# A feed-forward stage with two ternary products, recast as one pipeline over 128 row tiles

**Profiler page.** The page is one execution under the profiler, slowest core; times in us unless marked ns, Lnnn a source line. Parts: engine busy times, 40 slices in busy tenths (PEclk is TensorE's granted clock), DMA queues, the critical chain, the costliest instruction groups (busy, mean ns, idle before and its releaser), DMA issues. The chain is left out here.

```text
span 2501.7 us, 35649 instructions
## 1 busy us (share of the span) xinstructions
PE 1988.6 (79%) x13832; PEld 1119.9 (45%) x13832; DVE 1680.6 (67%) x2624; ACT 1008.4 (40%) x1514; POOL 583.8 (23%) x520
## 2 busy tenths in 40 slices
PE   2699989989975799999999478888873567777786
PEld 2365655556643344444444255555552223333332
DVE  6566666666556644444443677777766799999997
ACT  2233333333324433323333233433435756666672
POOL 0122122221110011110100011111110355556562
PEclk9999999999996799999999789999997889999997
DMA  7000000000101100000000300000000000000000
GB/s 272 1 1 1 1 1 1 1 1 1 68 1 70 43 0 0 0 0 0 0 0 1 119 1 1 1 1 1 1 1 34 1 1 17 17 17 17 17 17 34
DMA packets 22261, 47.76 MB, mean 19 GB/s; under 512 B 4465, under 2 KB 4593, under 8 KB 20721
## 3 DMA queue, kind: packets, MB, share of 16 engines
q1 hardware_dynamic: 22144, 46.10, 5.0%
HBM read 37.71 MB, written 8.39 MB: 18 GB/s over the span
## 5 line engine op out<-in xcount | busy, mean ns | idle before, releaser
L604 PE MATMUL psum<-w_mem,work_mem 128*128 128x512 f16 x1152 | 285.1, 406 | 64.9 <-DVE work_mem L745 61.0
L792 POOL TENSOR_TENSOR work_mem<-work_mem 128x616 f32<-128x616 f32 x128 | 155.8, 1217 | 759.5 <-DVE work_mem L698 759.5
L666 ACT ACTIVATE work_mem<-psum 77x1024 f16<-77x1024 f32 x128 | 130.6, 1020 | 380.7 <-PE psum L572 380.7
L522 PE MATMUL psum<-work_mem,w_mem 128*128 128x512 f16 x1152 | 263.1, 379 | 9.9 <-DVE work_mem L730 8.2
L1481 PE MATMUL psum<-work_mem,w_mem 128*128 128x512 f16 x1024 | 252.2, 398 | 7.0 <-DVE work_mem L1647 5.7
L1126 PE MATMUL psum<-w_mem,work_mem 128*128 128x512 f16 x1024 | 232.0, 389 | 17.1 <-DVE work_mem L1187 17.1
L1112 PE MATMUL psum<-work_mem,w_mem 128*128 128x512 f16 x1024 | 241.9, 379 | 0.0
L1469 PE MATMUL psum<-w_mem 128*128 128x512 f16 x512 | 139.7, 399 | 110.0 <-DVE w_mem L1617 97.8
L703 DVE TENSOR_TENSOR work_mem<-psum,work_mem 77x1024 f16<-77x1024 f32 x128 | 155.8, 1217 | 86.7 <-ACT work_mem L666 86.2
L604 PEld LDWEIGHTS psum<-w_mem,work_mem 128*128 128x128 f16 x1152 | 115.5, 103 | 215.7 <-DVE work_mem L745 70.1
L1711 POOL TENSOR_TENSOR work_mem<-work_mem 128x512 f32<-128x512 f32 x120 | 165.1, 1401 | 120.0 <-DVE work_mem L1610 120.0
(11 more groups left out here) (231 smaller groups left out, 3620.9 us busy)
## 6 DMA issues: line engine op xcount, KB each, us to landing
x_sb<-in_x SPq DMA_DIRECT2D x8, 1024.0 KB, 14.3
out_x<-x_sb SPq DMA_DIRECT2D x8, 1024.0 KB, 4.3
w_mem<-in_w_fc SPq DMA_DIRECT2D x1, 4096.0 KB, 14.7
work_mem<-in_w_proj SPq DMA_DIRECT2D x1, 4096.0 KB, 12.7
work_mem<-in_w2T SPq DMA_DIRECT2D x4, 1024.0 KB, 10.4
work_mem<-in_L_wkv SPq DMA_DIRECT2D x1, 3072.0 KB, 14.0
w_mem<-in_w1T SPq DMA_DIRECT2D x3, 1024.0 KB, 6.9
work_mem<-in_L_wq SPq DMA_DIRECT2D x1, 2048.0 KB, 7.6
```

The source lines that it names most:

```text
L522: last = pe.matmul(psum[:, bank(p), :], wq[:, wi, k, j * P:(j + 1) * P], xT[:, xi, k, :], start=(n == 0), stop=(n == 3 * KC - 1))
L604: last = pe.matmul(psum[:, bank(p), :], oT[:, t % 2, oi, c, :], wo[:, wi, c, :], start=(n == 0), stop=(n == 3 * OC - 1))
L666: act.activation(eT[0:NKEY, g0 % 2, 0].rearrange("p h n -> p (h n)"), psum[0:NKEY, 2:4, :].rearrange("p a n -> p (a n)"), ACT.Copy).then_i ...
L792: pool.tensor_tensor(e[:, g0 % 2], e[:, g0 % 2], mx[:, g0 % 2].unsqueeze(2).to_broadcast([P, 8, NKEY]), ALU.subtract).then_inc(less, 1)
```

**Starting point.**

- median of 3 runs: 2506.23 us (2500.69 to 2508.79)
- profiled execution: 2503.45 us, span 2501.7 us
- whole span, busy: PE 79%, DVE 67%, ACT 40%, POOL 23%
- 2200 to 2300 us, busy: DVE 94.74, PE 77.11, ACT 60.91, POOL 54.83 us; granted clock 0.97
- last stage: first product of it at 1960.45 us; last addition to x ends about 2497 us
- ScalarE, 1,024 columns (L666, another stage): 1,020 ns
- VectorE, 1,024 columns (L703, another stage): 1,217 ns

**Computes.**

```python
def act_quant(x):
    scale = 127.0 / jnp.clip(jnp.max(jnp.abs(x), axis=-1, keepdims=True), 1e-05)
    return jnp.clip(jnp.round(x * scale), -128, 127) / scale

def weight_quant(w):
    scale = 1.0 / jnp.clip(jnp.mean(jnp.abs(w)), 1e-05)
    return jnp.clip(jnp.round(w * scale), -1, 1) / scale
...
h = bit_linear(x, w1)                      # 512 -> 2048
h = depthwise_conv1d(h.transpose(0, 2, 1), conv_w, conv_b)   # 3 taps along the sequence
h = h.transpose(0, 2, 1)
h = jax.nn.silu(h)
return bit_linear(h, w2)                   # 2048 -> 512
...
x = x + _L1_ffn_ref(_layernorm(x, axis=-1), L1_ffn_w1, L1_ffn_conv_w, L1_ffn_conv_b, L1_ffn_w2)
```

**Modification.** All eight sequences are unrolled as one list of steps, one step for each of the 128 hidden tiles, and each piece of work of a sequence has a step number. The turned x has two buffers. It is turned in f32, the high half is copied from the bank by ScalarE and the low half subtracted from the bank by VectorE. Normalising goes to GpSimd. The first product has a ring of three banks instead of four, the second has four banks, so that each tile of h is used for all four row tiles at once; one bank is left for the turns, the maxima and the spread. SiLU and Abs take two tiles at once, and so does the maximum. y is a ring of 18 tiles. The rounding is one addition on ScalarE over two tiles, in f32, of a constant that leaves 1536 plus the integer in the low 16 bits as an f16; TensorE reads every other half word, and a product with the column sums of w2 takes the 1536 out. These column sums are made once, by 16 products behind the preparation of the weights. For the last sequence VectorE scales every other tile. In the diff what the functions above show as removed is mostly left out.

```diff
+HALF_ONES = 1536.0
+ROUND16 = ROUND + 0x6600
...
+                act.wait_ge(col_done, 1)
+                act.activation(colsum, psum[:, 0, :], ACT.Copy).then_inc(col_stored, 1)
+
+            def tensor(pe):
+                pe.wait_ge(rounded, 1)
+                for m in range(MH):
+                    last = pe.matmul(psum[:, 0, :], ones16, w2[:, m, :], start=(m == 0), stop=(m == MH - 1))
+                last.then_inc(col_done, 1)
...
+                pool.memset(ones16, 1.0).then_inc(steps16, 1)
+                pool.memset(minus12, -HALF_ONES / P).then_inc(steps16, 1)
+                pool.memset(round16, ROUND16).then_inc(steps16, 1)
...
+                dve.memset(holder16, 0.0).then_inc(rounded, 1)
+                dve.wait_ge(col_stored, 1)
...
+            z16 = s.cut([MH, SEQ, 2], F16)
+            s.at = 0
+            z = s.cut([MH, SEQ], F32)
+            xn = s.cut([NT, DM], F32)
+            YR, YC, FB, OB, MISC = 18, 6, 3, 3, 7
+            y = s.cut([YR, SEQ], F32)
+            yc = s.cut([YC, SEQ], F32)
+            ab = s.cut([2, SEQ], F32)
...
+            xT = sw.cut([2, 2, KC, SEQ], F16)
+            amax = sw.cut([2, SEQ], F32)
...
+            ho = sw.cut([2, NT], F32)
+            lb = sw.cut([SEQ], F32)
+            s_b, diag_s = sp.cut([SEQ], F32), sp.cut([NT, P], F32)
...
+            NP, LAST = MH // 2, NSEQ - 1
+
+            by_pool = [0, 1, 2, 3, 6, 10, 14]
+            STATS, RSTD, TILES, SCALE, DEQ, TURN = 4, 5, 6, 10, 11, 11
+            silu_at = [2 * p + 3 for p in range(NP)]
+            max_at = [2 * p + 4 for p in range(NP)]
+            HSCALE, SPREAD = MH + 2, MH + 3
+            f_at = [MH + 4 + 3 * r // 4 for r in range(MH)]
+            g_at = [f_at[2 * i + 1] + 1 for i in range(NP)]
+            s_at = [g_at[r // 2] + 1 + r % 2 for r in range(MH)]
+            ADD = s_at[MH - 1] + 1
+            STEPS = LAST * MH + ADD + 2
...
+            c_order, c_at = [], {}
+            for g in range(NSEQ * MH + 1):
+                if 1 <= g and (g - 1) % MH not in by_pool:
+                    c_order.append(g - 1)
+                if g < NSEQ * MH and g % MH in by_pool:
+                    c_order.append(g)
+            for i, r in enumerate(c_order):
+                c_at[r] = i
...
+            f_pool = [(b, r) for b in range(NSEQ) for r in range(MH) if b < LAST or r % 2]
+            f_dve = [(LAST, r) for r in range(0, MH, 2)]
...
+            def normalise(eng, seq, t):
+
+                norm.wait_rstd(eng, seq)
+                if seq:
+                    eng.wait_ge(misc_done, START + use_at["x", seq - 1, t] + 1)
+                eng.tensor_scalar(xn[:, t, :], x_sb[:, seq * NT + t, :], norm.mv[:, t, 0:1],
                                   norm.rstd[:, t:t + 1], ALU.subtract, ALU.mult).then_inc(normed, 1)
...
+                def turn_x(seq, t):
+                    u = use_at["x", seq, t]
+                    if u:
+                        pe.wait_ge(misc_free, START + u)
+                    pe.wait_ge(xd_done, START + seq * NT + t + 1)
+                    for k in range(KC):
+                        last = pe.transpose(psum[:, MISC, k * P:(k + 1) * P], xn[:, t, k * P:(k + 1) * P], id32[:])
                     last.then_inc(misc_done, 1)
...
+                def first(g):
+                    b, m = row_of(g)
+                    if m == 0:
+                        pe.wait_ge(misc_free, START + use_at["x", b, NT - 1] + 1)
+                    if g >= FB:
+                        pe.wait_ge(conv3, START + c_at[g - FB] + 1)
+                    for n in range(2 * KC):
+                        last = pe.matmul(psum[:, g % FB, :], w["w1"][:, n % KC, m * P:(m + 1) * P],
+                                         xT[:, b % 2, n // KC, n % KC, :], start=(n == 0), stop=(n == 2 * KC - 1))
+                    last.then_inc(fc_done, 1)
+
+                def second(b, m):
+                    if m == 0 and b:
+                        pe.wait_ge(out_free, START + b * NT)
+                    pe.wait_ge(hq_done, START + b * NP + m // 2 + 1)
+                    for t in range(NT):
+                        to = psum[:, OB + t, :]
+                        if m == 0:
+                            pe.matmul(to, w["minus12"], w["colsum"], start=True, stop=False)
+                        last = pe.matmul(to, z16[:, m, t * P:(t + 1) * P, 0], w["w2"][:, m, :], start=False,
+                                         stop=(m == MH - 1))
                         if m == MH - 1:
...
+                    for b, _ in rows(g, [SPREAD]):
+                        spread(b)
+                    for b, m in rows(g, s_at):
+                        second(b, m)
+                    if g // MH < LAST and TURN <= g % MH < TURN + NT:
+                        turn_x(g // MH + 1, g % MH - TURN)
 
...
+                def store_x(seq, t):
+                    act.wait_ge(misc_done, START + use_at["x", seq, t] + 1)
+                    if seq >= 2:
+                        act.wait_ge(fc_done, START + (seq - 1) * MH)
+                    act.activation(xT[:, seq % 2, 0, :, t * P:(t + 1) * P],
+                                   psum[:, MISC, :].rearrange("p (k n) -> p k n", k=KC), ACT.Copy).then_inc(x_hi, 1)
+
+                def middle(g):
+                    b, m = row_of(g)
+                    act.wait_ge(fc_done, START + g + 1)
+                    if g >= YC:
+                        act.wait_ge(silu, START + (g - YC) // 2 + 1)
+                    act.activation(yc[:, g % YC, :], psum[:, g % FB, :], ACT.Identity,
+                                   bias=cb[:, m:m + 1], scale=cw[:, m, 1:2]).then_inc(conv1, 1)
+                    if g in pool_rows:
+                        i = pool_rows.index(g)
+                        if i:
+                            act.wait_ge(added, START + i)
+                        act.activation(lb[:, 0:SEQ - 1], psum[:, g % FB, 0:SEQ - 1], ACT.Copy,
+                                       scale=cw[:, m, 0:1]).then_inc(left, 1)
+
+                def activate(b, p):
+                    r = b * MH + 2 * p
+                    for i in (r, r + 1):
+                        wait_convolved(act, i)
+                        if i >= YR:
+                            wait_scaled(act, *divmod(i - YR, MH))
+                    act.activation(y[:, r % YR:r % YR + 2, :], yc[:, r % YC:r % YC + 2, :], ACT.Silu).then_inc(silu, 1)
+
+                def absolute(b, p):
+                    r = b * MH + 2 * p
+                    act.wait_ge(silu, START + r // 2 + 1)
+                    if p == 0:
+                        if b:
+                            act.wait_ge(misc_done, START + use_at["max", b - 1] + 1)
+                        to = amax
+                    else:
+                        if p >= 2:
+                            act.wait_ge(maxed, START + b * NP + p - 1)
+                        to = ab
+                    act.activation(to, y[:, r % YR:r % YR + 2, :], ACT.Abs).then_inc(absd, 1)
+
+                def round_y(b, i):
+                    for r in (2 * i, 2 * i + 1):
+                        wait_scaled(act, b, r)
+                    act.activation(z[:, 2 * i:2 * i + 2, :], z[:, 2 * i:2 * i + 2, :], ACT.Identity,
+                                   bias=w["round16"]).then_inc(hq_done, 1)
...
                 round_up(0)
                 for t in range(NT):
...
+                    store_x(0, t)
+                for g in range(STEPS):
+                    if g < NSEQ * MH:
+                        middle(g)
+                    for b, p in rows(g, silu_at):
+                        activate(b, p)
+                    for b, i in rows(g, g_at):
+                        round_y(b, i)
+                    for b, p in rows(g, silu_at):
+                        absolute(b, p)
+                    if g // MH < LAST:
+                        if g % MH == SCALE:
+                            round_up(g // MH + 1)
+                        if TURN <= g % MH < TURN + NT:
+                            store_x(g // MH + 1, g % MH - TURN)
...
+                def store_x_lo(seq, t):
+                    dve.wait_ge(x_hi, START + seq * NT + t + 1)
+                    dve.tensor_tensor(xT[:, seq % 2, 1, :, t * P:(t + 1) * P],
+                                      psum[:, MISC, :].rearrange("p (k n) -> p k n", k=KC),
+                                      xT[:, seq % 2, 0, :, t * P:(t + 1) * P], ALU.subtract).then_inc(misc_free, 1)
...
+                def left_tap(g):
+                    dve.wait_ge(conv1, START + g + 1)
+                    c = yc[:, g % YC, 1:SEQ]
+                    dve.scalar_tensor_tensor(out=c, in0=psum[:, g % FB, 0:SEQ - 1], scalar=cw[:, g % MH, 0:1],
+                                             in1=c, op0=ALU.mult, op1=ALU.add).then_inc(conv2, 1)
+
+                def right_tap(g):
+                    if g in pool_rows:
+                        dve.wait_ge(conv1, START + g + 1)
+                        dve.wait_ge(left, START + pool_rows.index(g) + 1)
```

(177 more changed lines are left out.)

229 lines of the change are left out of this document (36 added, 193 removed).

**Forecast.** VectorE bounds the last stage, then TensorE at 53.5 us per sequence. Seven intervals save 75 us, column sums cost 5 to 9, the end saves about 10: net about −76 us, 2430 us, range 2402 to 2472.

**After the run.** The edit cost 1.3% of the run time.

The kernel takes 2537.85 us (median of 4 runs, 2534.05 to 2539.09) against 2505.95 us of the kernel before beside it: 1.0127 times as long, with a 95% interval of 1.0107 to 1.0147. The profiled execution has a span of 2535.5 us, 33.8 more than before.

The account below looks back on a forecast made before the run.

Parts of the forecast that it names:

- VectorE bounds the stage: Last stage, from about 1960 us to the end: VectorE sets the pace, busy 94.7 of the 100 us from 2200.
- TensorE's 110.0 us of waiting ahead of the second product: Last stage: most of the 110 us that TensorE waited there goes, since that wait is on the rounding.
- The busy times that it forecast: Last stage, per sequence: TensorE 49 to 54 us, VectorE about 40, ScalarE 45 to 48, GpSimd about 40.
- The price of 0.227 to 0.25 us for a product of TensorE: Last stage: 128 + 64 + 4 products of 512 columns at this busy time each, 44 to 49 us per sequence.
- an interval of 53.5 us: Time per sequence in the last stage, down from 64.2 us; seven intervals save 75 us.
- the wait for the rounding: TensorE's wait ahead of the second product in the last stage: most of its 110 us goes.
- The rival that was named: Last stage: a loop through the three-bank ring makes the kernel slower, about 2515 us; chance of slower 0.07.
- the ring of three banks closes a loop: First product's ring: TensorE over ScalarE and VectorE back takes over 12 us, interval 66 us; chance of slower 0.07.
- 5 to 9 were put down for the column sums: Ahead of the last stage: the column sums cost 5 to 9 us, since all engines meet behind them.
- The end from the last copy of the scales: From the last copy to the span's end, 36 us: cut by about 10 us, as four banks follow the rounding together.
- four products of some 0.25 us: TensorE, last stage, per sequence: the 4 in 128 + 64 + 4 products, at 0.227 to 0.25 us busy each.

**Why the prediction was wrong.**

**What held.** The prediction said that VectorE bounds the stage and that the change relieves it. It does: VectorE's busy share from 2100 to 2400 us fell from 96% to 68%. It also said that most of TensorE's 110.0 us of waiting ahead of the second product would go: 40.6 are left. The busy times that it forecast came out nearly: per sequence TensorE is busy for 52.4 us (49 to 54 forecast), VectorE for 44.2 (about 40), ScalarE for 43.6 (45 to 48) and GpSimd for 37.9 (about 40). Of VectorE's excess 2.2 us are the four dequantisings, at 1,017 ns each instead of 478. The price of 0.227 to 0.25 us for a product of TensorE was low: the two groups that it named give 0.246 (252.2/1,024) and 0.273 us (139.7/512), so 50 us for 196 products instead of 44 to 49.

**The step that failed.** The prediction made of these busy times an interval of 53.5 us, with 2430 us for the kernel. Since it had TensorE busy for 49 to 54 us of it, it put TensorE's waiting at about nothing, on the ground that the wait for the rounding would go. Measured were 66.2 us per sequence and 2537.85 us. TensorE's waiting did not go: it is 13.9 us per sequence, against 15.7 before. Of the 97.0 us in the seven intervals 38.4 stand ahead of the turns of x, 35.3 ahead of the second product and 22.3 ahead of the turn of the maxima, where before nearly all, 99.2 of 109.9, stood ahead of the second product. The wait changed its place, and the relief of VectorE shortened nothing.

**The main cause is the hand-over of the next x in TensorE's in-order stream, and the part of it that is shown with all work kept is the single bank of the turns.** With the next x left out altogether the interval fell from 66.2 to 56.9 us, which is 9.3 of the 12.7 us by which the forecast was short, and the kernel took 2457.65 us. In the changed kernel each of the four turns of a sequence (a turn is the transposition of one tile of x by TensorE) waits until ScalarE has copied and VectorE has subtracted the turn before out of the one bank, each in its own in-order stream. The kernel before had two banks, one copy per turn, and products of the second layer between the turns. With three rotating banks and all work kept, TensorE's wait for the emptying fell from 27.1 us to nothing (from the stage's first product on), the interval to 62.0 us, and the kernel to 2496.83 us, which is 0.9977 times the kernel before (0.9967 to 0.9987). The interval had grown by 2.0 us and falls by 4.2: without the wait for this bank the loss is a small gain. That run measures a price and is no kernel for use, since all eight banks are taken: it got its two banks from the second product, whose row tiles then add up in pairs. The same sharing, together with five banks in the ring of the first product, left the kernel at 2536.62 us; what it does alone was not run.

**The rest of the missing gain.** With the scale of h fixed the kernel took 2498.57 us, and with both hand-overs left out 2411.44 us, where 16 tiles take 50.6 us. Of these runs only the last reached the pace of the prediction. They also leave work out: the turns, maxima and spread are 25.2 + 8.6 + 9.9 us of TensorE in eight sequences, 5.5 per sequence, against 14.6 saved on 16 tiles; and without the next x VectorE is busy for 10.8 us less per sequence, ScalarE for 4.3 and GpSimd for 8.6. So the savings of these runs are upper bounds of what the hand-overs cost by waiting. How the 5 us that the next x costs beyond the bank split between the chain ahead of the first turn and its work was not separated, and no run put the turns at other steps.

**The rival that was named.** The prediction gave 66 us per sequence and 2515 us for the case that the ring of three banks closes a loop. It had the right side but not the cause, and that its 66 us meet the 66.2 measured is luck: with five banks in the ring the interval stayed at 66.1 us, and the kernel took 2536.62 us. Nor was it GpSimd's normalising, at 2,152 ns a tile: put back on VectorE, where it then took 572 ns, it left 2535.32 us.

**The other terms.** The first product of the stage starts at 1969.92 instead of 1960.45 us, 9.5 later (5 to 9 were put down for the column sums); in the runs with the same code ahead of it the start lies between 1963.8 and 1972.8 us, so this term is not known better than that. The end from the last copy of the scales shrank by 6 us (29.6 instead of 35.6), not 10. One term was missing: the first sequence, in which no second product runs, takes 2042.4 − 1969.9 = 72.5 us up to its scales, against 56.0 before, 16.5 more. Most of it belongs to the same hand-over: with three banks for the turns it takes 66.8 us, and with the next x left out 55.2. With seven intervals 2.0 us longer this gives 9.5 + 16.5 + 14 − 6 = 34 us, the measured difference of the spans.

**The clock is part of the price.** The same 1,024 + 512 products keep TensorE busy for 267.2 + 149.1 us instead of 252.2 + 139.7, 24 us more, while the granted clock from 2100 to 2400 us is 0.87 instead of 0.95. It is 0.90 with three banks for the turns, 0.92 without the next x, and from 2100 to 2350 us 0.95 without both hand-overs: it rises as the stops go. In TensorE's own account the intervals grew by slower and added work, not by more waiting: over the seven of them it was busy for 26.7 us more and idle for 12.9 less. Added work is the correction by the column sums, 18.9 us in the stage or 2.4 per sequence, where four products of some 0.25 us were forecast. No run changed the clock alone.

**What to carry to other kernels.**

Busy times give a lower bound of an interval, not the interval: before taking work off the limiting engine, follow what the next engine waits for in its own order, and price a round trip TensorE, ScalarE, VectorE and back for each buffer that exists only once. Here a single bank for the turns instead of three cost 4.2 us per sequence, more than the 2.0 us by which the whole change lost. In a profile after such a change, compare the idle time of the next engine in sum (here 15.7 and 13.9 us per sequence); if it only changed its releaser, the gain has been turned into a new wait.

**What the runs showed of the hardware.**

After some stops TensorE's products ran at half pace. In the changed kernel it waited 3.75 us up to 2186.43 us for the first rounding, and from 2186 to 2190 us the granted clock is 0.50, the level of 1.2 GHz; consecutive products start 0.43 us apart there, and 0.22 us where the clock is 1.00. The Trainium skill, "TensorE: Matmul & The Clock Gate", Part 1 ("Wait — 56ns, not 53.3ns?"), gives 426.7 ns for 512 columns while the array is cold and 215.7 once warm; this trace agrees.

Dequantising 512 columns took VectorE 0.48 us in the stage's preparation, where GpSimd was idle, and 1,017 ns on average over the stage; in the kernel before all 32 took 473 to 488 ns. From 2139.61 us three of them took 4.02 us, most of that time while GpSimd scaled tiles. The Trainium skill, "SBUF — State Buffer", "Who interferes with whom", says that such an instruction can take a pair of ports shared with GpSimd, and that the later of the two then waits; the trace fits that, but no run took GpSimd's work away there alone.
